# A loop over 50 places on VectorE: where the block numbers are loaded, and where two state operations stand

### What is the reference?

```python
support = jnp.einsum('ni,oi->no', layernorm(x), W) + W_bias
output = segment_sum(support[col] * edge_attr[:, None], row, 6250)   # 100000 edges
x = x + output
xn = layernorm(x)
x_proj = einsum(xn, W_ih) + b_ih + b_hh
def step(carry, xp):                       # over 6250 rows
    gates = xp + h @ W_hh.T
    i, f, g, o = split(gates, 4)
    c = sigmoid(f) * c + sigmoid(i) * tanh(g)
    h = sigmoid(o) * tanh(c)
...
x = x + 2.0 * lstm_out + prefix * fw_att + suffix * bw_att
```

### Which lines change?

VectorE loaded the twelve numbers of a half turn (`blocks_of_group`) at its beginning, behind `hidden(u, q, 0)` and `products(u, q, 1)` of the half turn before. Now it loads the next half turn's numbers right behind the last addition, `add(9)`, and those two calls follow the next half turn's first addition, `add(0)`, ahead of `state(u - 1, p, 1)`, which stood there already. The first load is made ahead of the loop, and the last half turn's two calls behind it.

```diff
-            def blocks_of_group(g):
+            def load_group(g):
                 dve.reg_load(regs, table[0:1, ds(g * LOADED + FULL, LOADED)])
+
+            def blocks_loaded():
                 return [dve.snap(r, min_val=0, max_val=(NB - 1) * D) for r in regs[0:PACE]]
...
-                vals = blocks_of_group(g) if count > 0 else None
+                vals = blocks_loaded() if count > 0 else None
                 hot(0)
                 add(0, vals)
                 if leaving:
+                    hidden(u - 1, p, 0)
+                    products(u - 1, p, 1)
                     state(u - 1, p, 1)
                 hot(1)
                 add(1, vals)
...
                 if stepping:
                     state(u, q, 0)
                 add(9, vals)
-                if stepping:
-                    hidden(u, q, 0)
-                if stepping:
-                    products(u, q, 1)
+                if tiles_at(it + q, 1 - q) > 0:
+                    load_group(g + 1)
...
+            load_group(0)
             for h in range(FIRST, 2 * LAG):
                 place(h // 2, h % 2)
...
+            hidden(SEGL - 2, 0, 0)
+            products(SEGL - 2, 0, 1)
             state(SEGL - 2, 0, 1)
             hidden(SEGL - 2, 0, 1)
```

### What does the profiler show before the change?

How to read it: one execution, slowest core, us unless ns; L and a number is a source line. 1 busy time by engine, 2 the same in 40 slices (tenths; PEclk the granted TensorE clock), 3 DMA queues, 4 the chain that set the end, 5 groups by cost and what they waited for, 6 DMA issues and landing times.

```text
span 1595.9 us, 36211 instructions
## 1 busy us (share of the span) xinstructions
PE 1386.4 (87%) x9451; PEld 1226.0 (77%) x9451; DVE 1318.6 (83%) x4072; ACT 637.3 (40%) x2150; POOL 1024.3 (64%) x1087
## 2 busy tenths in 40 slices
PE   5688784777878876999999999999999999999991
PEld 2457784666666653899999999999999988999990
DVE  8799886999999977888888888888888745666665
ACT  0525660000000000444444444444444477777770
POOL 0225645777777777777777776777777400888883
PEclk9799986989999987999999999999999999999995
DMA  9111102333433333444444443444444444433435
GB/s 237 51 40 52 31 12 58 95 87 92 139 86 96 89 93 100 132 144 142 153 132 153 126 154 122 154 128 154 125 152 127 142 131 120 128 119 119 127 93 162
DMA packets 60867, 183.27 MB, mean 115 GB/s; under 512 B 20474, under 2 KB 22050, under 8 KB 59810
## 3 DMA queue, kind: packets, MB, share of 16 engines
q0 software_dynamic: 41312, 98.34, 22.3%
q1 hardware_dynamic: 19500, 84.30, 16.7%
HBM read 141.25 MB, written 41.17 MB: 114 GB/s over the span
## 4 chain that ended last, share of the span: by engine, by line
PE 60%; DVE 11%; issue 6%; DVEq 2%; POOL 1%; ACT 1%; DMA 1%; ACTq 0%; POOLq 0%
PE bank L2015 14%; PE bank L1965 13%; PE bank L2009 11%; PE bank L2002 8%; PE bank L1917 6%; PE bank L1880 5%; DVE big_a L1233 3%; DVE big_b L1481 1%; PE bank L1984 1%; PE bank L1975 1%; DVEq L1297 1%; DVE big_a L1694 1%; DVE big_c L1440 1%; DVE big_a L1228 1%; POOL big_a L586 1%
## 5 line engine op out<-in xcount | busy, mean ns | idle before, releaser
L633 POOL DMA_INDIRECT big_a<-support_scratch,stg_g x510 | 486.9, 955 | 172.1 <-issue 141.8
L1965 PE MATMUL bank<-big_a,big_c 128*125 128x256 f32 x1020 | 306.1, 391 | 15.7 <-issue 4.5
L586 POOL DMA_INDIRECT big_a<-support_scratch,stg_g x224 | 213.8, 954 | 75.8 <-issue 57.2
L2015 PE MATMUL bank<-big_c 128*128 128x125 f32 x2048 | 256.8, 281 | 4.6 <-DVE big_c L1453 3.4
L2015 PEld LDWEIGHTS bank<-big_c 128*128 128x128 f32 x2048 | 241.3, 191 | 15.4 <-issue 7.1
L1481 DVE TENSOR_TENSOR big_b<-big_b,bank 125x256 f32 x510 | 212.5, 417 | 41.0 <-PE bank L1965 38.5
L1565 DVE TENSOR_SCALAR big_c<-consts_sb,listed 128x125 f32<-128x125 f32 x510 | 188.9, 371 | 46.9 <-PE bank L1965 42.6
L2002 PEld LDWEIGHTS bank<-xt,w_ih 128*128 128x128 f32 x1600 | 209.1, 192 | 11.1 <-ACT xt L696 0.7
L2009 PEld LDWEIGHTS bank<-big_c 128*128 128x128 f32 x1600 | 209.1, 192 | 10.9 <-ACT bank L810 0.4
L2002 PE MATMUL bank<-xt,w_ih 128*128 128x125 f32 x1600 | 209.5, 275 | 0.5 <-ACT xt L696 0.5
L2009 PE MATMUL bank<-big_c 128*128 128x125 f32 x1600 | 209.9, 275 | 0.0
(11 more groups left out here) (308 smaller groups left out, 2320.2 us busy)
## 6 DMA issues: line engine op xcount, KB each, us to landing
big_c<-gate_input_scratch SPq DMA_DIRECT2D x64, 508.0 KB, 3.5
gate_input_scratch<-pr SPq DMA_DIRECT2D x25, 1016.0 KB, 4.3
big_a<-support_scratch,stg_g POOLq DMA_INDIRECT x734
support_scratch<-pr SPq DMA_DIRECT2D x12, 448.0 KB
big_b<-in_x SPq DMA_DIRECT2D x2, 1904.0 KB
out<-big_a SPq DMA_DIRECT2D x2, 1456.0 KB
big_b<-in_x SPq DMA_DIRECT2D x1, 1792.0 KB
out<-big_a SPq DMA_DIRECT2D x1, 1344.0 KB
```

What stands on the lines that cost most here:

```text
L586: pool.indirect_dma_start(out=ring[:, s, :], out_offset=None, in_=sup_d, in_offset=bass.IndirectOffsetOnAxis(ap=stg_g[:, q, j:j + 1], axis ...
L633: pool.indirect_dma_start(out=ring[:, s, :], out_offset=None, in_=sup_d, in_offset=bass.IndirectOffsetOnAxis(ap=stg_g[:, r, n:n + 1], axis ...
L1965: mm(bank[4 + POSITION[n] % PSR][0:SEGS, 0:D], oneh[:, s % HELD, 0:SEGS], ring[:, s, :], start=True, stop=True).then_inc(prod, 1)
L2015: return mm(home, w_hh[:, k, g:g + P], h_s[:, q, k, :], start=False, stop=True, skip_group_check=True)
```

### What were the times without the change?

| what | value |
|---|---|
| time, median of 3 runs | 1592.95 us |
| time of the profiled execution, its span | 1597.74 us, 1595.9 us |
| TensorE matmul busy | 1386.4 us (87%) |
| VectorE busy | 1318.6 us (83%) |
| GpSimd busy | 1024.3 us (64%) |
| ScalarE busy | 637.3 us (40%) |
| 700 to 1000 us, inside the stage: TensorE, VectorE, GpSimd busy | 296.99, 259.94, 220.62 us of 300 |
| granted TensorE clock, 700 to 1000 us | 1.00 |

### What did the forecast say?

TensorE was taken to bound the place stage. Of 13.5 us lost in waits at tile 3, 11 us were to come back, giving 1582 us, between 1574 and 1592; faster by over 0.3% had chance 0.74.

### What happened to the run time?

The kernel now needs 0.83% less time.

The changed kernel takes 1580.88 us (median of 5 runs, 1576.82 to 1581.88) against 1593.96 us (median of 5, 1589.33 to 1595.02): a ratio of 0.9917, 95% interval 0.990 to 0.9934. It is 13.1 us faster. The profiled execution took 1581.09 us, span 1579.2 us.

The account below looks back on a forecast made before the run.

Parts of the forecast that it names:

- The main cause: VectorE's 0.85 us register load in each of 51 half turns delays the first addition, which TensorE's tile 3 needs.
- The size of the loss: In the place stage, TensorE's waits at tile 3 cost 0.27 us per half turn, 13.5 us over 50.
- The part of it that comes back: Most of the 13.5 us at tile 3 should go, taken as 11 us; some waits reappear elsewhere.
- How much earlier the first addition comes: On VectorE the load begins some 0.9 us earlier, ahead of hidden and two products; the first addition about 0.9 us sooner.
- The state operations' results are not wanted there yet: Behind the first addition, half 1's state lands about when it did; TensorE takes the hidden values only at tile 5.
- VectorE or GpSimd as the next bound: Both nearly dense, some waits reappear; strongest rival: VectorE bounds, loses 0.2 us per half turn, 1603 us (slower: 0.08).
- Tile 0's wait in every second half turn, counted as fixed: TensorE's idle stretch of 0.29 us where its own loop turns, in every second half turn, taken as unaffected.

### Why was the prediction right, and which of its terms were off?

The time was forecast at 1582 us and measured at 1580.88 us. In what follows the marker is the one weight load of TensorE (L1991 before, L1996 after) that comes once in each half turn, ahead of tile 0; a tile's place is the start of its weight load.

**The main cause, as forecast and shown.** In the kernel before, VectorE's 0.85 us load of the block numbers stood between the last addition of one half turn and the first of the next, behind three state operations. TensorE's tile 3 waits for that first addition. In the two half turns from 901.51 us on tile 3 began 4.60 and 4.16 us after the marker, 0.06 us behind the end of the addition; where nothing held it up, in the changed kernel, it began at 4.21 and 3.83. The change lets the load run under the last addition; the first addition ends about 0.6 us earlier, tile 3 no longer waits, and two half turns take 25.54 us instead of 26.13. Two runs show the link from both sides. A load lengthened from 0.85 to 1.60 us in the old order made every regular half turn 0.76 us longer (13.61 against 12.85 us) and the kernel 31.9 us slower. The load moved alone, with the state operations left where they were, took 1577.1 us.

**The size of the loss: right.** The forecast read 0.27 us per half turn from a stretch early in the stage, 13.5 us over 50 half turns. From the stage's first marker to its last, 49 half turns, the kernel before took 630.8 us, and with the load moved alone it took 617.3 us: 13.5 us less. In the regular later stretch the idle rows alone (0.34 and 0.24 us) would have told less than the distance between markers did: tile 3 was late by 0.39 and 0.33 us.

**The part of it that comes back: right in size, by luck.** The forecast took 11 of the 13.5 us as gain and left the rest to new waits on VectorE or GpSimd. The changed kernel's stage took 619.7 us, 11.1 us less than before, and copies of the two programs, run as kernels of their own, gave 11.9 us. The missing 2.4 us were not lost to a busy VectorE or GpSimd but in the half turns where the loop turns: these take about 13.0 us in the changed kernel and 12.85 with the load moved alone, while the others take 12.5 us in both. Part of that is lost at tile 4, as told below. The 13.1 us between the medians agree with this within their interval (10.5 to 15.9 us).

**How much earlier the first addition comes: less than forecast.** The forecast had it about 0.9 us earlier, because the load no longer stands behind three operations. Measured against the marker, its end moved from 4.54 and 4.10 us to 3.98 and 3.49: 0.56 and 0.61 us. Where the loop turns, the load did start 0.97 us earlier against the last addition, but the branch and its register work came behind the load instead of beside the state operations: the load ends at 894.46, the one-hot that precedes the addition starts at 895.39. In the other half turns the load itself had little to win. Before, it began at 916.75, 0.59 us after the last addition's start, while two of the three operations had yet to run (916.82 and 917.02); now it begins 0.04 us after that start. The smaller lead was still enough, since tile 3 was late by no more than 0.39 us in the half turns read here.

**The state operations' results are not wanted there yet: wrong in part.** The forecast said that the state of half 1 would land when it did and that TensorE takes the hidden values only at tile 5; it missed tile 4. Where the loop turns, `state` of half 1 ends 4.91 us behind the marker, before 4.74. ScalarE takes the tanh of it first and only then copies the summed weights that tile 4 multiplies with. ScalarE's timeline of the changed kernel has that copy here:

```profile
897.41 0.25 ACT L894 COPY big_c<-bank 80x125 f32<-80x125 f32 x1
```

It ends at 897.66, and tile 4 begins at 897.77, 1.40 us behind tile 3 instead of 1.32. So in the half turns where the loop turns the changed kernel gives some 0.1 us back, and at tile 4 it has nothing to spare: with the load at 1.60 us it became 32.9 us slower, because tile 3 came 0.59 and 0.48 us later in two half turns that follow each other and tile 4 stood 1.57 us behind tile 3 in both. With the load moved alone the copy ends 0.59 us before tile 4, and two half turns take 25.37 us.

**VectorE or GpSimd as the next bound: not seen.** In the changed kernel VectorE still waits for TensorE before addition 8, 0.23 us ahead of the one at 892.34, and the waits of TensorE's weight loads from 700 to 1200 us name no gather.

**Tile 0's wait in every second half turn, counted as fixed: it stayed,** 0.29 us in a half turn before and 0.35 us in one after. The profile names an addition of VectorE as its end, but the addition that tile 0 needs, that of the summed weights' product, had ended at 890.59, and tile 0 began at 892.87. TensorE's loop (L2120) has its branch between the two, 0.21 us from 892.2 on. No run took the loop away, so that it is the cause is likely and not shown.

Which of the two parts made the gain has a plain answer: either. With the state operations moved and the load left at the beginning of the half turn the kernel took 1579.7 us, because the load then also follows the last addition directly.

### What carries over to other kernels?

When two engines pass results back and forth, look for the sequencer's own work (register loads, branches) at the seam between two rounds, which no busy time shows, and put it behind the last instruction that must come before it. Measure the loss between two equal markers, and over the whole stage, not by the idle column. Before moving other work behind the seam, follow its results through every engine that takes them in order: the engine that wants them next may not be the one that uses them.

### What did the runs show of the hardware that was not expected?

A register load's time grows with the number of values: 0.60 us for 8 (L1293, median 600 ns), 0.85 us for 12 and 1.60 us for 24, which is about 63 ns for each further one. The Trainium skill, "DMA: Bandwidth & Descriptors", section "Latency and other measured facts", gives a floor of about 600 ns for a `tensor_load`, which is how the profile names these rows; the shortest load of eight values here, 594 ns, agrees with it as a size, but the growth with the count is what counted here. The kernel loads twelve numbers and uses ten.

VectorE's sequencer ran the load while VectorE still added: in the changed kernel it began at 893.61, 0.09 us after the addition's start, and the addition ran until 893.93. In the kernel before, a load began at 916.75, ahead of the two products (916.82 and 917.02) that stand before it in the program. Instructions issued after the load did not start before it had ended; in the kernel with the load moved alone the load ran from 947.34 for 0.85 us, and `hidden`, the next in order, began at 948.23, 0.57 us after VectorE fell idle. The profile names ScalarE's tanh (L857) as what `hidden` waited for, but that had ended at 947.67.
